# The first attention's scores in pieces of one PSUM bank, three banks for each kind of score, and single rounds of the product with V

### What is the reference?

```python
q, k, v = (proj(Wq), proj(Wk), proj(Wv))          # 2 batches x 16 heads x 1024 x 16
q = _apply_rope(q, cos, sin); k = _apply_rope(k, cos, sin)
scores = jnp.einsum('bhqd,bhkd->bhqk', q, k) / math.sqrt(dh)
scores = jnp.where(causal, scores, jnp.finfo(jnp.float32).min)
probs = jax.nn.softmax(scores, axis=-1)
attn = jnp.einsum('bhqk,bhkd->bhqd', probs, v)
```

### What does the change do?

A row or column of more than 512 scores is made, and read, in two pieces of one bank each, so that a head has 12 pieces of each kind instead of 8. S1 and ST have three single-bank buffers each, and piece t waits for the reading of piece t - 3. The maxima of a row's two pieces go into a small tile `half`, and `join` takes the smaller of the negated ones and signals `c_ready`, which SyncE waits for. Scores by rows run 9 pieces ahead instead of 6. The ten rounds of the product with V stand at ten steps of a pair, one at each, instead of four. SyncE transposes the keys of a head ahead of the queries of an earlier one, and the queries behind.

```diff
--- before.py
+++ after.py
@@ -480,15 +480,20 @@
...
     tm_in = [g.sem(f"a0_turned_max{i}") for i in range(2)]
-    v_in = g.sem("a0_v_in")
+    v_in, c_ready = g.sem("a0_v_in"), g.sem("a0_max_column")
     FETCH = 5
     ROUNDS = 2 * CH + 2
-    SESSIONS = {1: (0, 1, 2), 3: (3, 4), 7: (5, 6), 9: (7, 8, 9)}
-    ZT_STEP, TURN_STEP, Z_STEP = 11, 13, 15
-    ORDER = (0, 7, 1, 6, 2, 5, 3, 4)
-    EARLY = 6
+    SESSIONS = dict(zip((3, 4, 6, 7, 9, 10, 12, 13, 15, 16), range(ROUNDS)))
+    ZT_STEP, TURN_STEP, Z_STEP = 18, 20, 22
+    ROWS = ((7, 0), (0, 0), (7, 1), (1, 0), (6, 0), (2, 0), (6, 1), (5, 0), (5, 1), (4, 0), (4, 1), (3, 0))
+    COLS = ((7, 0), (0, 0), (3, 1), (6, 0), (0, 1), (2, 1), (1, 0), (5, 0), (2, 0), (3, 0), (1, 1), (4, 0))
+    NS = len(ROWS)
+    NB_ = 3
+    EARLY = 9
     with ExitStack() as c:
...
@@ -499,17 +504,26 @@
...
         rinv = g.sb("a0_rinv", [P, 4, CH], F32, c)
-        ST = [g.bank[0].rearrange("p a n -> p (a n)"), g.bank[1][:, 0, :]]
-        S1 = [g.bank[2].rearrange("p a n -> p (a n)"), g.bank[1][:, 1, :]]
+        half = g.sb("a0_half", [P, 2, 2, BT // 2], F32, c)
+        ST = [g.bank[0][:, 0, :], g.bank[0][:, 1, :], g.bank[1][:, 0, :]]
+        S1 = [g.bank[2][:, 0, :], g.bank[2][:, 1, :], g.bank[1][:, 1, :]]
         zT = g.bank[3][:, 0, :]
...
-        def s1_place(t):
-            return S1[t % 2][:, 0:(BT - ORDER[t]) * P]
+        def row_tiles(t):
+            i, c4 = ROWS[t]
+            return 4 * c4, min(4, i + 1 - 4 * c4)
+        def col_tiles(k):
+            kb, c4 = COLS[k]
+            return kb + 4 * c4, min(4, BT - kb - 4 * c4)
...
-            return (2, k - (BT - EARLY)) if k >= BT - EARLY else (1, k + EARLY)
+            return (2, k - (NS - EARLY)) if k >= NS - EARLY else (1, k + EARLY)
...
@@ -574,33 +588,37 @@
...
             def _(sp):
-                def turn(m):
+                def turn_keys(m):
                     sp.wait_ge(w_in[m % 2], FETCH * (m // 2 + 1))
+                    if m >= 4:
+                        sp.wait_ge(st_ready, (m - 3) * NS)
+                    sp.dma_start_transpose(kT[m % 4][:, :, :], kh[m % 2].rearrange("p t d -> p (t d)")
+                                           ).then_inc(t_in[m % 2], 16)
+                def turn_queries(m):
                     if m >= 2:
-                        sp.wait_ge(s1_ready, (m - 1) * BT)
+                        sp.wait_ge(s1_ready, (m - 1) * NS)
                     sp.dma_start_transpose(qT[m % 2][:, :, :], qh[m % 4].rearrange("p t d -> p (t d)")
                                            ).then_inc(t_in[m % 2], 16)
-                    if m >= 4:
-                        sp.wait_ge(st_ready, (m - 3) * BT)
-                    sp.dma_start_transpose(kT[m % 4][:, :, :], kh[m % 2].rearrange("p t d -> p (t d)")
-                                           ).then_inc(t_in[m % 2], 16)
-                turn(0)
-                turn(1)
+                for m in range(2):
+                    turn_keys(m)
+                    turn_queries(m)
                 w_load(sp, 0)
...
                 for m in range(NH):
-                    sp.wait_ge(m_ready, (m + 1) * BT)
+                    if m + 2 < NH:
+                        turn_keys(m + 2)
+                    sp.wait_ge(c_ready, m + 1)
                     if m >= 2:
-                        sp.wait_ge(st_ready, (m - 1) * BT)
+                        sp.wait_ge(st_ready, (m - 1) * NS)
                     sp.dma_start_transpose(qmT[m % 2][:, :, :], qh[m % 4].rearrange("p t d -> p (t d)")
...
                     if m + 2 < NH:
-                        turn(m + 2)
+                        turn_queries(m + 2)
                     if 0 <= m - 3 < WJOBS:
...
@@ -609,23 +627,22 @@
...
             def max_scores(pe, t, m, s):
-                i = BT - 1 - ORDER[t]
+                i, c4 = ROWS[t]
+                k0, n_ = row_tiles(t)
                 if t == 0:
                     pe.wait_ge(t_in[s % 2], m * 16 + (32 - 16 * (s % 2)))
-                if not (isinstance(m, int) and m == 0 and t < 2):
-                    pe.wait_ge(m_ready, m * BT + (t - 1))
-                ps = s1_place(t)
-                keys = kT[s].rearrange("p t d -> p (t d)")
-                for c4 in range(-(-(i + 1) // 4)):
-                    w_ = min(4, i + 1 - 4 * c4) * P
-                    diag = c4 == i // 4
-                    pe.matmul(ps[:, c4 * 512:c4 * 512 + w_], qT[s % 2][:, i, :],
-                              keys[:, c4 * 512:c4 * 512 + w_], start=True, stop=not diag)
-                    if diag:
-                        ins = pe.matmul(ps[:, i * P:(i + 1) * P], g.identb[:, :], g.maskb[:, :],
-                                        start=False, stop=True)
+                if not (isinstance(m, int) and m == 0 and t < NB_):
+                    pe.wait_ge(m_ready, m * NS + (t - NB_ + 1))
+                ps = S1[t % NB_]
+                diag = k0 + n_ == i + 1
+                ins = pe.matmul(ps[:, 0:n_ * P], qT[s % 2][:, i, :],
+                                kT[s].rearrange("p t d -> p (t d)")[:, k0 * P:(k0 + n_) * P],
+                                start=True, stop=not diag)
+                if diag:
+                    ins = pe.matmul(ps[:, (n_ - 1) * P:n_ * P], g.identb[:, :], g.maskb[:, :],
+                                    start=False, stop=True)
                 ins.then_inc(s1_ready, 1)
...
@@ -635,7 +652,7 @@
...
                     pe.wait_ge(v_in, n0 + 2)
-                    pe.wait_ge(e_ready, n0 * BT + 2 * BT)
+                    pe.wait_ge(e_ready, n0 * NS + 2 * NS)
                 for j in range(CH):
...
@@ -661,7 +678,7 @@
...
                 pe.nop().then_inc(pv_ready, 1)
-                for t in range(BT):
+                for t in range(NS):
                     max_scores(pe, t, 0, 0)
...
@@ -671,35 +688,31 @@
...
-                    if not (which == "first" and h == 0 and k < 2):
-                        pe.wait_ge(e_ready, n * BT + (k - 1))
-                    kb = ORDER[k]
-                    width = (BT - kb) * P
-                    queries = qmT[s % 2].rearrange("p t d -> p (t d)")
-                    for c4 in range(-(-width // 512)):
-                        w_ = min(512, width - c4 * 512)
-                        ins = pe.matmul(ST[k % 2][:, c4 * 512:c4 * 512 + w_], kT[s][:, kb, :],
-                                        queries[:, kb * P + c4 * 512:kb * P + c4 * 512 + w_],
-                                        start=True, stop=c4 > 0)
-                        if c4 == 0:
-                            ins = pe.matmul(ST[k % 2][:, 0:P], g.maskb[:, :], g.identb[:, :],
-                                            start=False, stop=True)
+                    if not (which == "first" and h == 0 and k < NB_):
+                        pe.wait_ge(e_ready, n * NS + (k - NB_ + 1))
+                    kb, c4 = COLS[k]
+                    q0, n_ = col_tiles(k)
+                    ins = pe.matmul(ST[k % NB_][:, 0:n_ * P], kT[s][:, kb, :],
+                                    qmT[s % 2].rearrange("p t d -> p (t d)")[:, q0 * P:(q0 + n_) * P],
+                                    start=True, stop=c4 > 0)
+                    if c4 == 0:
+                        ins = pe.matmul(ST[k % NB_][:, 0:P], g.maskb[:, :], g.identb[:, :],
+                                        start=False, stop=True)
                     ins.then_inc(st_ready, 1)
...
                         max_scores(pe, t, n + ahead, (s + ahead) % 4)
-                    if h * BT + k == TURN_STEP and which != "first":
+                    if h * NS + k == TURN_STEP and which != "first":
                         turn_z(pe, p - 1)
...
                     for h in range(2):
-                        for k in range(BT):
+                        for k in range(NS):
                             step(which, p, n0 + h, s0 + h, h, k)
-                            if which != "first":
-                                for r in SESSIONS.get(h * BT + k, ()):
-                                    value_round(pe, r, p - 1, n0 - 2, (s0 + 2) % 4)
+                            if which != "first" and h * NS + k in SESSIONS:
+                                value_round(pe, SESSIONS[h * NS + k], p - 1, n0 - 2, (s0 + 2) % 4)
                 all_pairs(pe, pair)
...
@@ -716,15 +729,17 @@
...
                         n, s = n0 + h, s0 + h
-                        for k in range(BT):
-                            act.wait_ge(st_ready, n * BT + (k + 1))
+                        for k in range(NS):
+                            act.wait_ge(st_ready, n * NS + (k + 1))
                             if which != "first" and h == 0 and k == 0:
                                 act.wait_ge(pv_ready, p)
-                            kb = ORDER[k]
-                            act.activation(pT[s][:, off[kb]:off[kb + 1]], ST[k % 2][:, 0:(BT - kb) * P],
+                            kb, c4 = COLS[k]
+                            n_ = col_tiles(k)[1]
```

(28 more changed lines are left out.)

### What did one profiled run look like?

The page is one execution under the profiler, slowest core; times in us unless marked ns, Lnnn a source line. Parts: engine busy times, 40 slices in busy tenths (PEclk is TensorE's granted clock), DMA queues, the critical chain, the costliest instruction groups (busy, mean ns, idle before and its releaser), DMA issues. The chain is left out here.

```text
span 1617.9 us, 36349 instructions
## 1 busy us (share of the span) xinstructions
PE 1387.0 (86%) x12837; PEld 977.7 (60%) x12837; DVE 1058.9 (65%) x2213; ACT 811.7 (50%) x1660; POOL 374.9 (23%) x796
## 2 busy tenths in 40 slices
PE   3848999998669999999889999999988797899933
PEld 2414555555546776767676666776767635799921
DVE  4856777774768888888823888888881378322219
ACT  1215555655127777777712777777770127122300
POOL 0444665420201111111110111011101000677710
PEclk9969999999879999999999999999999699899965
DMA  3038999961026655555620655555551420799737
GB/s 97 1 65 168 255 248 235 214 139 28 1 76 124 133 134 127 135 133 127 137 45 11 136 129 126 132 131 129 133 119 29 149 69 1 212 294 296 217 123 259
DMA packets 463401, 215.08 MB, mean 133 GB/s; under 512 B 412082, under 2 KB 434448, under 8 KB 463072
## 3 DMA queue, kind: packets, MB, share of 16 engines
q1 hardware_dynamic: 438672, 164.54, 43.3%
q0 software_dynamic: 12000, 36.90, 7.7%
q10 hardware_dynamic: 12656, 12.72, 2.4%
HBM read 81.97 MB, written 31.52 MB: 70 GB/s over the span
## 5 line engine op out<-in xcount | busy, mean ns | idle before, releaser
L1053 PE MATMUL bank<-a_pt,v_part 128*128 128x128 f16 x3456 | 234.4, 219 | 40.0 <-DVE z_part L1143 27.0
L1053 PEld LDWEIGHTS bank<-a_pt,v_part 128*128 128x128 f16 x3456 | 206.6, 98 | 74.9 <-issue 31.9
L1124 DVE TENSOR_REDUCE a_negm<-bank 128x1 f32<-128x1024 f32 (+7 forms) x256 | 192.6, 753 | 82.7 <-PE bank L1037 82.5
L737 DVE TENSOR_REDUCE a_qh<-bank 128x1 f16<-128x1024 f32 (+7 forms) x256 | 182.4, 755 | 86.4 <-PE bank L627 84.7
L1032 PE MATMUL bank<-a_k,a_q 128*128 128x512 f16 (+3 forms) x1152 | 228.6, 326 | 0.2
L1116 ACT ACTIVATE a_ph<-a_p,a_rinv 128x1024 f16<-128x1024 f32 (+7 forms) x256 | 198.2, 775 | 54.9 <-POOL a_rinv L995 51.7
L725 ACT ACTIVATE a_p<-bank 128x1024 f32<-128x1024 f32 (+7 forms) x256 | 158.0, 650 | 129.7 <-PE bank L682 113.2
L1158 DVE SCALAR_TENSOR_TENSOR a_ph<-a_p,a_rinv,a_ph 128x1024 f16<-128x1024 f32 (+7 forms) x256 | 207.2, 810 | 1.7 <-ACT a_ph L1116 1.7
L995 POOL TENSOR_TENSOR a_rinv<-a_rinv,p_scale 128x1 f32<-128x1 f32 x256 | 49.2, 192 | 646.0 <-DVE a_rinv L1137 645.8
L1105 ACT ACTIVATE a_p<-bank,a_negm 128x1024 f32<-128x1024 f32 (+7 forms) x256 | 189.2, 739 | 5.0 <-DVE a_negm L1124 4.9
L904 PE MATMUL bank<-x_part,wsplit 128*128 128x512 f16 x768 | 188.2, 382 | 4.0 <-PEq L188 1.8
(11 more groups left out here) (203 smaller groups left out, 2212.9 us busy)
## 6 DMA issues: line engine op xcount, KB each, us to landing
wgu<-in_wgu SPq DMA_DIRECT2D x64, 352.0 KB
choice_rows<-zero POOLq DMA_DIRECT2D x24, 512.0 KB, 4.9
c_rows<-choice_rows ACTq DMA_DIRECT2D x16, 768.0 KB, 10.8
wsplit<-w_parts POOLq DMA_DIRECT2D x30, 384.0 KB, 3.8
wd<-in_wd SPq DMA_DIRECT2D x64, 176.0 KB
pw_in<-in_wqkv SPq DMA_DIRECT2D x16, 384.0 KB, 5.1
w_parts<-pw_part SPq DMA_DIRECT2D x16, 384.0 KB, 3.0
a_pt<-a_ph SPq DMA_TRANSPOSE x256, 2.9
```

The costliest lines, as they stand in the source:

```text
L737: dve.tensor_reduce(qh[s][:, i, MC:MC + 1], s1_place(t), AX.X, ALU.max, negate=True).then_inc(m_ready, 1)
L1053: ins = eng.matmul(Z_ps[:, cols], g.vs[par][v_][:, k, :], turned[slot][:, a * blocks[j] + k, :], start=(k == 0 and (v_, a) == PARTS[0]), s ...
L1124: eng.tensor_reduce(negm[:, par, j:j + 1], S_ps[j % 4][:, 0:blocks[j] * P], AX.X, ALU.max, negate=True).then_inc(m_ready, 1)
```

### How fast was the old version?

| what | before |
|---|---|
| median of 3 runs | 1618.82 us (1618.26 to 1623.51) |
| profiled execution | 1619.65 us, span 1617.9 us |
| mean granted TensorE clock | 0.941 of full speed |
| row maxima (VectorE, L737) | 256 of 755 ns on average, from 105.8 to 378.1 us |
| exponentials (ScalarE, L725) | 256 of 650 ns on average, from 120.1 to 389.2 us |
| idle time of VectorE before the maxima | 86.4 us, 84.7 of it until TensorE's scores (L627) |
| idle time of ScalarE before the exponentials | 129.7 us, 113.2 of it until TensorE's scores (L682) |

### Did it help?

Run time went up by 0.57%.

The changed kernel takes 1633.6 us (median of 14 runs, 1626.12 to 1639.3); the kernel before took 1622.72 us beside it (14 runs). The ratio is 1.0057, with a 95% interval of 1.0043 to 1.0071: slower by 0.6%, where 1600 us had been forecast. The profiled execution took 1633.88 us, with a span of 1632.2 us and a mean granted clock of 0.94.

The account below looks back on a forecast made before the run. It took TensorE to pace the first attention: 1.5 us of waits removed less 0.3 us for six more switches, 1.2 us a pair, times 16 pairs, 19 us, giving 1600 us, between 1586 and 1616 us.

Parts of the forecast that it names:

- TensorE paces the loop: First attention, 105.8 to about 390 us: TensorE busy 47.3 of 50 us, VectorE 36.2, ScalarE 29.9.
- the matmuls stay the same: First attention: the change leaves the matmuls as they are, in number and width.
- 1.5 to 2.4 us a pair were really lost in waits: First attention: of some 2.6 us a pair of idle weight loads, part hides behind the last matmul; 1.5 to 2.4 us lost.
- the extra work of VectorE: VectorE reads four more pieces a head, about 0.6 us more, and a join of some 0.2 us.
- 7.3 us of VectorE a head: First attention: with the added reads and join VectorE holds near 7.3 of 8.7 us a head, still under TensorE.
- The price of a border: Ten switches to the rounds instead of four: about 0.2 us fixed each, mostly overlapped; six more cost some 0.3 us a pair.
- two thirds of the waits: First attention: three equal banks and single rounds remove two thirds of TensorE's waits, 1.0 to 1.8 us a pair.
- 1.2 us a pair saved: First attention, net sum: 1.5 us less 0.3 us a pair, times 16 pairs, 19 us.
- The way to the slower side: Each single round pays 0.42 us of idle weight loads; six more a pair cost 40 us, near 1634 us; slower 0.10.
- the 25 us of waits: Waits removed in the first attention, set against the 40 us of six more rounds a pair in the slower case.

### Why was the prediction wrong?

**The main cause.** The product with V of a pair of heads is done in ten rounds, groups of small matmuls between the matmuls of the scores. Before, the rounds stood in four sessions of two or three; the change lets each stand alone, ten breaks in the scores where there were four. Each costs TensorE 0.20 us, 0.10 us ahead of a round and 0.10 us behind it, in which the array takes in no columns. That is 1.2 us a pair (1.99 us beside the rounds for 0.80 us), and a pair became 1.23 us longer, 18.25 us for 17.03 us. With the ten rounds gathered in four sessions again and all else left as changed, the kernel took 1615.3 us, 1.2% or 20 us less, and the waits for maxima stayed the same to the hundredth of a microsecond.

**The second cause.** The three banks for each kind of score did remove the many small waits for the readers VectorE and ScalarE, but a new one of 1.22 us a pair stood up behind the output of z (the five multiplications by which VectorE writes out the finished product with V once a pair), and 0.30 us until z was copied, so that all waits went only from 1.88 to 1.78 us. Before, a session of three rounds ran beside that output and covered it: the output lay at 257.45 us and took 0.74 us, the session started at 257.58 us and took 1.49 us. The change puts the first round five steps behind it, a single one, and with three banks TensorE can go three pieces ahead and no further. With the sessions and the way of z back at their old places and the pieces and banks as changed, the kernel took 1600.2 us, 1.5% less than the kernel before; the waits were down to some 0.5 us a pair, the longest for a maximum 0.67 us in one of ten pairs, and a pair took 15.64 us, 1.29 us less than with the rounds merely gathered. How much of this is the z output itself is less certain: doubling its multiplications, 0.74 us, made a pair of the changed kernel 0.29 us longer, and 0.14 us with the sessions and the way of z at their old places (one early pair left out, with a DMA wait of its own).

Point by point:

- That TensorE paces the loop, that the matmuls stay the same, and that 1.5 to 2.4 us a pair were really lost in waits held: the starts of its matmuls show 1.88 us. So did the extra work of VectorE: the maxima of a piece of 512 scores take 687 ns, of two such pieces 1374 ns where 1366 ns had been reckoned. (Its 7.3 us of VectorE a head should be 7.1 us by its own rows, 36.18 of 50 us and 0.8 us more; 37.56 of 50 us were measured, 6.9 us a head.)
- The price of a border was mis-sized. From the records of sessions of three and of two rounds (1.49 and 1.06 us) the forecast took some 0.2 us as fixed, called it mostly overlapped and put down 0.3 us a pair for six more. Nothing overlaps: it is 1.2 us. That 0.2 us is also the size of a border is luck. The fixed part of the record is the last matmul's way through the array (0.38 us recorded, 0.22 us until the next can start), and half of a border lies ahead of the first round, outside the record. Even the single rounds alone, in the kernel before, made it 0.54% slower.
- The step that failed most is that two thirds of the waits, 1.0 to 1.8 us a pair, would go (two thirds of 1.5 to 2.4 us is 1.0 to 1.6 us). The forecast followed the small waits, blamed the sessions for them, and did not ask what the long instructions of VectorE, the z output, would stand beside once the rounds moved. Of the waits 0.10 us went; with the sessions kept at their old places some 1.4 us went. Where the forecast had 1.2 us a pair saved, 1.23 us a pair were lost.
- The way to the slower side that the forecast named, the idle 0.42 us of the weight loads paid behind each round, gave 1634 us and came close to the 1633.6 us by luck, as two errors cancel. Of the 0.42 us only 0.10 us is lost behind a round, and 0.10 us ahead of it, half in all; but the 25 us of waits that it took off did not go either.
- Not foreseen: the stage starts some 8 us faster (first copy of z, of which ScalarE makes one a pair, at 142.43 for 150.49 us). With short pieces VectorE is busy 4.96 of 5 us while the pipeline fills, for 3.57 before, and the granted clock reaches the upper of its two levels earlier (0.89 for 0.50 from 110 to 115 us). Without it the changed kernel would be 16 us behind at the end of the stage instead of 7.9 us. The single rounds have no part in this: put alone into the kernel before, they leave the first copy at 151.49 us. Which of the shorter pieces, the earlier transposes of the keys and the longer lead does it was not separated.

### What carries over to other kernels?

Here each group of small matmuls of another shape paid 0.20 us for its borders with the rest. Price such a border from the starts of the matmuls on either side of it and not from the lengths of the records, multiply it by the number of groups, and take it as fully paid until a row shows that it overlaps. When buffers are made equal and finer, look for the longest instruction or chain of each reader, and put the work that asks nothing of that reader right behind it: a spread-out schedule covers many small waits and uncovers the long one. An idle time of the weight loads that is the same whatever is named as its releaser, here 0.42 us behind nine rounds of ten with ScalarE or nothing named, is no wait for that engine, and only 0.10 us of it was lost.

### What did the runs show of the hardware?

Between score matmuls on the whole 128 x 128 array and the rounds, which write 17 partitions in each of four groups of 32, TensorE leaves 0.10 us unused on either side, the same at 8 of 8 places of a pair before and at 20 of 20 in the changed kernel. The Trainium skill, page "TensorEngine Tiling (Array Packing)", section "Key Properties" under "Tiling Modes", says that changing the tiling mode drains the engine. The traces are in keeping with it, at 0.10 us each way. That the width of the data type alone does it is not borne out: the f32 transposes of z on the whole array stand in the kernel before without a gap. Its timeline:

```profile
254.11 0.22 PE L627 MATMUL bank<-maskb,identb 128*128 128x128 bf16 x1
...
254.16 0.61 PE L658 MATMUL bank<-identf,a_zt 128*128 128x128 f32 x4
...
254.61 0.38 PE L682 MATMUL bank<-a_qm,a_k 128*128 128x512 f16 x1
```

The mask's matmul of 128 columns starts 0.05 us before the first transpose, and the four transposes are over 0.45 us after their start, when the next score matmul begins. No run changed the tiling alone, so the drain as the cause of the 0.10 us is the page's, and the size is the traces'.

A second reading stays open. A weight load takes 0.10 us too, and among scores it starts with the matmul before its own, but behind a round only with its own. Timeline of the changed kernel:

```profile
257.89 0.10 PEld L696 LDWEIGHTS bank<-a_qm,a_k 128*128 128x128 f16 x1 [0.42 <-ACT a_p L740]
257.89 0.39 PE L696 MATMUL bank<-a_qm,a_k 128*128 128x512 f16 x1
...
258.12 0.22 PE L640 MATMUL bank<-a_k,a_q 128*128 128x128 f16 x1
258.12 0.10 PEld L644 LDWEIGHTS bank<-maskb,identb 128*128 128x128 bf16 x1
258.17 0.22 PE L644 MATMUL bank<-maskb,identb 128*128 128x128 bf16 x1
```

No run tells a drain from a weight load that is not hidden.

Another thing: readings on VectorE that follow each other without a wait cost less than the sum of their means. Maxima of 512, 256 and 128 take 687, 417 and 283 ns by the record, but in the timeline the next one starts 0.08 to 0.09 us before the record of the last has ended, as in the two, of 512 and of 128, that took 0.89 us together in the kernel with the new pieces and the sessions at their old places. So where the scores lie ready, four more pieces a head cost VectorE less than the sum of their durations.
